# Combine, attention norm, weight folding and features as one chunk-by-chunk stage

### What does this kernel compute?

```python
x = x + gb * _L0_ffn_ref(h, ...)             # first experts: y = cw0 * out_a + cw1 * out_b
h = _layernorm(x, axis=-1) * (1 + ca) + sa   # attention norm of layer 1
# _L1_attn_ref, x.shape = (4, 512, 128), H = 16, DH = 64, M = 32
dd = jnp.einsum('bhnd,md->bhnm', dn * data, P)
diag = (jnp.sum(data * data, axis=-1) * 0.5 * dn * dn)[..., None]
mx = jnp.max(dd, axis=-1, keepdims=True) if is_query else jnp.max(dd)
return ratio * (jnp.exp(dd - diag - mx) + EPS)
```

### What was edited?

The tail of `moe("f0")` is left out there (`keep=cw0` hands over the weights of the combination), and `layernorm("a1")`, `attention_weights` and `features` are replaced by one unrolled stage `front`. In it chunk 0 is combined, normed and split ahead of the tiles; the pieces of the chunks behind it stand between the tiles of earlier chunks. The norm's last step is on VectorE. `loads1` goes to `attention()`, and `sel` shrinks from 32 to 16 rows.

```diff
-        sel = sb("sel", [96, 32, P], BF16)
+        sel = sb("sel", [96, NS, P], BF16)
...
-                    for c in range(NC):
+                    for c in range(0 if keep else NC):
                         for k in range(2):
                             part = y_rows[k * T + c * CH:k * T + (c + 1) * CH]
...
-        with ExitStack() as aw:
-            layernorm("a1", 1, 0, 1, beside=attention_weights(aw))
-        rq.close()
...
-        def features():
+        def front(y_rows, cw):
...
+                norm = ChunkNorm("a1", 1, 0, 1, ctx, MEAN, VAR, ring=1)
...
+                    for c in range(NC):
+                        for k in range(2):
+                            part = y_rows[k * T + c * CH:k * T + (c + 1) * CH]
+                            sp.dma_start(yb[:, k, c * TPC:(c + 1) * TPC, :],
+                                         part.rearrange("(t p) d -> p t d", p=P)).then_inc(y_loaded[c], 16)
+                        if c == 0:
+                            sp.wait_ge(zero_ready, 1)
+                            sp.dma_start(pt2[0:DH, 0:M], a["pt"]).then_inc(s_pt, 16)
+                            sp.dma_start(pt2[DH:P, M:2 * M], a["pt"]).then_inc(s_pt, 16)
...
+                    turn_results(0)
+                    pe.wait_ge(x0_added, 1)
+                    norm.mean(pe, 0)
+                    turn_results(1)
+                    norm.variance(pe, 0)
+                    pe.wait_ge(x0_added, 2)
+                    norm.mean(pe, 1)
+                    pe.wait_ge(wp_split, 2)
+                    pe.wait_ge(w_low_ready, 2)
+                    for c in range(NC):
+                        for t in range(TPC):
+                            if t == 0:
+                                pe.wait_ge(hs_ready, c + 1)
+                            project(c, t, 0)
+                            if t == 2 and c + 2 < NC:
+
+                                pe.wait_ge(norm.log_ready, c + 2)
+                                turn_results(c + 2)
+                            project(c, t, 1)
+                            if t == 0:
+
+                                if c + 1 < NC:
+                                    pe.wait_ge(norm.centred, c + 2)
+                                turn_h(c)
+                            if t == 1 and c + 1 < NC:
+                                pe.wait_ge(hx_ready, c + 1)
+                                norm.variance(pe, c + 1)
+                            for s in range(2):
+                                features_of(c, t, s)
+                            if t == 3 and c + 2 < NC:
+                                pe.wait_ge(x0_added, c + 3)
+                                norm.mean(pe, c + 2)
...
+                    scale_results(0)
+                    scale_results(1)
+                    norm.square(act, 0)
+                    norm.root(act, 0)
+                    for c in range(NC):
                         for t in range(TPC):
+                            k = c * TPC + t
+                            square(k, 0)
+                            square(k, 1)
+                            if t == 0 and c + 1 < NC:
+                                norm.square(act, c + 1)
+                            if t == 1:
+                                act.wait_ge(hx_psum, c + 1)
+                                act.activation(hx[:, c * TPC:(c + 1) * TPC, :].rearrange("p t d -> p (t d)"),
+                                               bank(X_BANK), ACT.Copy).then_inc(hx_ready, 1)
+                            if k > 0:
+                                exponentials(k - 1)
+                            if t == 1 and c + 1 < NC:
+                                norm.root(act, c + 1)
+                            if t == 0 and c + 2 < NC:
+                                scale_results(c + 2)
+                    exponentials(NT - 1)
...
+                    def split(c):
+                        pool.wait_ge(norm.h_ready, c + 1)
+                        pool.tensor_tensor(hs_high[:, c % HS, :], h[:, toks(c)], one, ALU.mult).then_inc(hs_step, 1)
+                        pool.wait_ge(hs_step, c)
+                        pool.tensor_tensor(hs_low[:, c % HS, :], h[:, toks(c)], hs_high[:, c % HS, :].bitcast(F32),
+                                           ALU.subtract).then_inc(hs_ready, 1)
+
+                    for c in range(NC):
                         for t in range(TPC):
+                            k = c * TPC + t
                             for s in range(2):
+                                pool.wait_ge(sq_ready[s], k + 1)
+                                if k > 0:
+                                    pool.wait_ge(dg_ready[s], k)
                                 pool.tensor_tensor(half[:, s], sq[:, s, :, 0:DH // 2], sq[:, s, :, DH // 2:DH],
                                                    ALU.add).then_inc(half_ready[s], 1)
+                            if t == 2 and c + 1 < NC:
+                                split(c + 1)
 
...
+                    def add_results(c):
+                        dve.wait_ge(y_loaded[c], 32)
+                        for t in range(c * TPC, (c + 1) * TPC):
+                            dve.wait_ge(z_scaled, t + 1)
+                            dve.scalar_tensor_tensor(z[:, t % RZ, :], yb[:, 1, t, :], cw[:, 1, t:t + 1], z[:, t % RZ, :],
+                                                     ALU.mult, ALU.add).then_inc(z_ready, 1)
+
+                    def add_x(c):
+                        dve.wait_ge(zt_psum, (c + 1) * TPC)
+                        dve.scalar_tensor_tensor(x[:, toks(c)], bank(ZT(c)), mod[:, 0, 5:6], x[:, toks(c)],
+                                                 ALU.mult, ALU.add).then_inc(x0_added, 1)
+
+                    def scale_h(c):
+                        norm.norm(dve, c)
+                        dve.wait_ge(norm.normed, c + 1)
+                        dve.tensor_scalar(h[:, toks(c)], norm.xc[:, 0, :], norm.scale, norm.shift,
+                                          ALU.mult, ALU.add).then_inc(norm.h_ready, 1)
+
...
+                    for b, w2 in enumerate((wk2, wq2)):
+                        dve.wait_ge(s_wkq[b], 16)
+                        dve.tensor_copy(w2[0][:], wqk[b][:]).then_inc(w_high_ready, 1)
+                    for b in range(2):
+                        dve.wait_ge(wp_psum, b + 1)
+                        dve.tensor_scalar(wp[:, b, :], bank(b), DN, None, ALU.mult).then_inc(wp_ready, 1)
+                    dve.wait_ge(wp_ready, 2)
+                    for b, w2 in enumerate((wkp2, wqp2)):
+                        dve.tensor_copy(w2[0][:], wp[:, b, :]).then_inc(wp_high, 1)
+                    for b, w2 in enumerate((wkp2, wqp2)):
+                        dve.wait_ge(wp_high, b + 1)
+                        dve.tensor_tensor(w2[1][:], wp[:, b, :], w2[0][:].bitcast(F32),
+                                          ALU.subtract).then_inc(wp_split, 1)
+                    dve.wait_ge(s_rest, 48)
+                    dve.tensor_tensor(ga_bo[:], mod[:, 1, 2:3], bo[:], ALU.mult)
+
+                    add_results(0)
+                    add_x(0)
+                    add_results(1)
+                    norm.centre(dve, 0)
+                    add_x(1)
+                    scale_h(0)
+                    dve.wait_ge(norm.h_ready, 1)
+                    dve.tensor_copy(hs_high[:, 0, :], h[:, toks(0)]).then_inc(hs_step0, 1)
+                    dve.wait_ge(hs_step0, 1)
+                    dve.tensor_tensor(hs_low[:, 0, :], h[:, toks(0)], hs_high[:, 0, :].bitcast(F32),
+                                      ALU.subtract).then_inc(hs_ready, 1)
+                    norm.centre(dve, 1)
+                    for c in range(NC):
                         for t in range(TPC):
+                            tile(c * TPC + t)
+                            if t == 0 and c + 2 < NC:
+                                add_results(c + 2)
+                            if t == 1 and c + 1 < NC:
+                                scale_h(c + 1)
+                            if t == 1 and c + 2 < NC:
+                                add_x(c + 2)
+                            if t == 2 and c + 2 < NC:
+                                norm.centre(dve, c + 2)
 
...
                 @block.sync
                 def _(sp):
+                    issue(sp, loads1)
                     for c in range(NC):
                         out_rows.store(sp, c)
```

More of the change, by code:

```diff
@@ L90, in build @@
         lg = sb("lg", [P, NT, NE])
+        cw0 = sb("cw0", [P, 2, NT])
         before_less_one = sb("before_less_one", [P, P], BF16)
@@ L305, in moe @@
         def moe(tag, layer, width, den_eps, with_bias, gate_col, w1, w3, w2, weights_loaded, n_weights,
-                loads=(), store=None, given=None):
+                loads=(), store=None, given=None, keep=None):
             ctx = ExitStack()
@@ L346, in moe @@
                 ob = sb(f"ob_{tag}", [P, NB, P], on=ctx)
-                yb = sb(f"yb_{tag}", [P, 2, NT, P], on=ctx)
-                z = sb(f"z_{tag}", [P, RT, P], on=ctx)
```

(187 more changed lines are left out.)

38 lines of the change are left out of this document (9 added, 29 removed).

### Where does the old version spend its time?

The page is one execution under the profiler, slowest core; times in us unless marked ns, Lnnn a source line. Parts: engine busy times, 40 slices in busy tenths (PEclk is TensorE's granted clock), DMA queues, the critical chain, the costliest instruction groups (busy, mean ns, idle before and its releaser), DMA issues. The chain is left out here.

```text
span 796.9 us, 8281 instructions
## 1 busy us (share of the span) xinstructions
PE 561.2 (70%) x2238; PEld 347.8 (44%) x2238; DVE 519.4 (65%) x834; ACT 351.3 (44%) x595; POOL 438.9 (55%) x348
## 2 busy tenths in 40 slices
PE   6681477775777677459999664999597832877772
PEld 3230122222222224337777433888357721766661
DVE  3574999999999973833443254899949746333333
ACT  4776544343443426223333245688653531322332
POOL 2065599898997981037777402787300002477770
PEclk9895689999999998569999957999797975899995
DMA  4000545433345317701111232200000010111115
GB/s 122 4 7 3 117 108 114 97 106 105 100 105 111 98 48 217 211 23 51 51 54 49 63 79 88 71 0 0 0 1 0 14 41 20 30 54 51 50 49 166
DMA packets 43975, 53.40 MB, mean 67 GB/s; under 512 B 6304, under 2 KB 28896, under 8 KB 43552
## 3 DMA queue, kind: packets, MB, share of 16 engines
q1 hardware_dynamic: 38944, 42.70, 19.6%
q0 software_dynamic: 4992, 10.23, 4.3%
HBM read 44.39 MB, written 8.52 MB: 66 GB/s over the span
## 5 line engine op out<-in xcount | busy, mean ns | idle before, releaser
L1084 PE MATMUL PS<-prod,ident 128*128 128x512 f32 x256 | 135.1, 658 | 37.3 <-POOL prod L1149 32.9
L1149 POOL TENSOR_TENSOR prod<-st,cs 128x1024 f32<-128x1024 f32 x64 | 149.0, 2351 | 17.5 <-DVE st L1188 17.5
L1188 DVE TENSOR_TENSOR_SCAN st<-PS,st,db 128x512 f32<-128x512 f32 x128 | 156.0, 1275 | 0.0
L1120 ACT ACTIVATE PS<-delta,a_neg 128x512 f32<-128x512 f32 x128 | 88.1, 691 | 113.9 <-DVE st L1188 113.9
L539 POOL DMA_INDIRECT xb_f<-h_rows_f,src_f x78 | 75.5, 968 | 60.6 <-DVE src_f L636 37.5
L446 PE MATMUL PS<-expert_w,xt_f 128*128 x312 | 103.3, 456 | 0.1
L547 POOL DMA_INDIRECT y_rows_f<-ob_f,dest_f x78 | 76.9, 985 | 47.6 <-DVE ob_f L663 29.3
L1084 PEld LDWEIGHTS PS<-prod,ident 128*128 128x128 f32 x256 | 50.2, 206 | 98.3 <-POOL prod L1149 51.0
L504 ACT ACTIVATE sg_f<-PS 128x352 f32<-128x352 f32 (+1 forms) x78 | 33.1, 424 | 118.4 <-PE PS L446 118.4
L658 DVE TENSOR_TENSOR hid_f<-sg_f,PS 128x352 f32<-128x352 f32 (+1 forms) x78 | 36.8, 472 | 73.3 <-PE PS L446 52.7
L446 PEld LDWEIGHTS PS<-expert_w,xt_f 128*128 128x128 f32 x312 | 55.9, 199 | 16.3 <-issue 2.8
(11 more groups left out here) (276 smaller groups left out, 1040.8 us busy)
## 6 DMA issues: line engine op xcount, KB each, us to landing
cs<-bc_rows SPq DMA_DIRECT2D x64, 256.0 KB, 3.5
bb<-bc_rows SPq DMA_DIRECT2D x20, 256.0 KB, 4.4
yb_f<-y_rows_f SPq DMA_DIRECT2D x16, 256.0 KB, 5.0
expert_w<-in_w SPq DMA_DIRECT2D x2, 1408.0 KB, 7.9
expert_w<-in_w SPq DMA_DIRECT2D x4, 512.0 KB, 9.4
h_rows_f<-rows_f SPq DMA_DIRECT2D x8, 256.0 KB, 2.3
expert_w<-in_w SPq DMA_DIRECT2D x2, 1024.0 KB, 5.9
xb_f<-h_rows_f,src_f POOLq DMA_INDIRECT x78, 2.5
```

Source lines behind the costliest of these rows:

```text
L1084: mm = pe.matmul(bank(Y_BANK + j), ident[:], prod[:, n % RP, j, :], start=(n == 0), stop=(n == NS - 1))
L1120: act.activation(bank(DA_BANK + (n % RA) * HV + j), delta[:, j, c * CH:(c + 1) * CH], ACT.Exp, scale=a_neg[:, j, n:n + 1]).then_inc(da_rea ...
L1149: pool.tensor_tensor(prod[:, n % RP], st[:, n], cs[:, n % RC, :].unsqueeze(1).broadcast_to([P, HV, CH]), ALU.mult).then_inc(prod_ready, 1)
L1188: dve.tensor_tensor_scan(st[:, n, j, :], bank(DA_BANK + (n % RA) * HV + j), db[:, n % RB, j, :], initial=st[:, n, j, CH - 1:CH], op0=ALU.m ...
```

### What were the times without the change?

| | us |
|---|---|
| median of 3 runs | 799.05 |
| the profiled execution | 798.74 |
| its span in the profile | 796.9 |
| TensorE busy | 561.2 (70%) |
| VectorE busy | 519.4 (65%) |
| ScalarE busy | 351.3 (44%) |
| GpSimd busy | 438.9 (55%) |
| TensorE matmuls of the stretch 492.5 to 500 us | 5.48 of 7.5 |
| TensorE matmuls of the stretch 573 to 640 us | 57.55 of 67 |

### What did the forecast say?

It took engines waiting on each other for 41.6 us before the first feature product, then nearly full VectorE and TensorE, as the limits. Terms: -13.8 + 8.5 + 1.5 = -3.8 us, giving 795 us, range 788 to 801.

### What happened to the run time?

The kernel now needs 0.79% more time.

| | before | after |
|---|---|---|
| median of 10 runs each, us | 798.16 | 804.55 |
| ratio, 95% interval | | 1.0079, 1.0057 to 1.0101 |
| span of the profiled execution, us | 796.9 | 803.5 |
| last scatter to first feature product, us | 41.64 | 34.73 |
| first product to end of the last `fq` (the last VectorE step of a tile), us ("the loop") | 75.54 | 90.32 |

The kernel got slower by 0.8%. The head did get shorter, by 6.9 us, half of what was forecast; the loop grew by 14.8 us, against a forecast of 10. Together these make +7.9 us between the last scatter and the end of the features. The rest of the two profiled spans differs by 1.3 us the other way, which is within the spread of single runs (802 to 808 us after).

What follows compares the result with a forecast made beforehand.

Steps and rivals of the forecast that it cites:

- VectorE is saturated, so the inserted pieces lengthen the loop by their own price, 8.5 us: Feature loop: combines, residual adds and norm steps moved onto VectorE, busy 67.44 of 73 us, add 8.5 us.
- Stalls and GpSimd beside SBUF-only operations may add 1.5 us: Feature loop: non-overlapping VectorE and TensorE extras, and GpSimd running beside VectorE's SBUF-only operations, may add 1.5 us.
- The first product comes 13.8 us earlier: Head before the loop: with only chunk 0 combined and normed first, the first feature product moves from 494.52 to about 480.7 us.
- Loads issue near 457 us: Head: scatter, boundary with barrier and y loads stay; loads issue near 457 us, the last scatter being at 452.88.
- The folding ends near 468: Head: the folding of the weights, ahead of the combine on VectorE, ends near 468 us.
- The last step, from the folding's end to the first product: Head: combining chunk 0 takes about 2.6 us, its norm and splitting about 10, so the first product comes at about 480.7.
- The strongest way to the other side: Loop: in-order queues of five engines interlock, twelve pieces each stall a microsecond or more; over 18 us growth, about 804 us; slower: 0.13.
- Unrolling gives back little; the expert load is off the path: New stage: unrolling gains little, and the moved expert load and smaller selector are off the path; no size given.

### Why was the prediction wrong?

The prediction was 795 us, 788 to 801, with 0.64 on faster. The kernel took 804.55 us against 798.16, a ratio of 1.0079 (1.0057 to 1.0101).

**The main cause.** The change takes the combine and the norm of the later chunks out of a stretch in which engines wait and puts them into a tile loop whose two slowest engines were nearly full (TensorE busy 70.94 and VectorE 64.76 of 74.85 us), where they cost more than the waiting that they save. Of the loop's growth 5.4 us are VectorE instructions of these pieces held up beside GpSimd's half sums. The loop, from the first feature product to the end of the last `fq`, grew from 75.54 to 90.32 us, the head ahead of it shrank from 41.64 to 34.73 us. With the inserted pieces left out the same unrolled loop took 74.74 us and the kernel 791.47, in one run.

**VectorE is saturated, so the inserted pieces lengthen the loop by their own price, 8.5 us: near in size, not shown as mechanism.** With GpSimd nearly idle in both kernels (its half sums narrowed to 128x16) the loop was 82.95 us with the pieces and 73.52 without, 9.4 us apart; VectorE was busy 7.8 us longer and not busy 1.6 us longer. But VectorE was not the fuller engine. The prediction read 67.44 us of VectorE against 66.29 of TensorE from a stretch that starts 5.5 us into the loop and ends 2.9 us after it; in the loop itself TensorE was busy 70.94 us and VectorE 64.76. TensorE's list alone gives the 9.4 us as well: 4.7 us more work and 4.8 us more not busy.

**"Stalls and GpSimd beside SBUF-only operations may add 1.5 us": this term was mis-sized.** It measured 7.0 us: 1.6 of more time not busy on VectorE, as above, and 5.4 from GpSimd. Narrowing GpSimd's half sums to 128x16, the rest of the sums left out, shortened the new loop by 7.4 us and that of the kernel before by 2.0. The prices were taken from rows of stages in which GpSimd was idle. Beside a half sum of 1.29 us, four weighed results took 2.43 and 3.17 us instead of 1.13, a multiply of the norm 1.25 to 1.72 instead of 0.6, a scaling 1.41 to 1.53 instead of 0.55. The warning stood in the trace before: in its loop a tensor operation of 16 columns with both inputs in SBUF (`mq`) took 402 ns, and 175 with the half sums narrowed.

**"The first product comes 13.8 us earlier": the term that failed most.** It came 6.9 us earlier, by two steps.
- "Loads issue near 457 us", 4.1 us after the last scatter: they issued 8.95 us after it, 4.8 us later. GpSimd's drain (the entry that closes its instruction list) of 7.64 us at the end of the experts' stage was not in the sum; in the kernel before it lay under the combine. Taking the combine out of that stage laid it bare: SyncE was done at 456.4 us and the stage ended at 461.6. This is read from the trace; no run takes the drain away.
- "The folding ends near 468", 11 us behind the first load: it ended 13.65 us behind it, 2.65 us later. Its 32 matmuls took 7.3 us instead of the 3.8 of before: TensorE had been idle for 13.4 us and was granted 0.50 of its clock, 1.2 GHz. Those 3.5 us are more than the 2.65; how the 11 us were made up the prediction doesn't say.
- The last step, from the folding's end to the first product, was forecast at 12.7 us and took 12.1.
- With the folding moved under the drain the first product came 26.7 us after the last scatter and the kernel took 795.55 us, ratio to before 0.9976 (0.9957 to 0.9996), though the drain stayed as bare and the loop nearly as long (89.27 us).

**The strongest way to the other side (the engines' queues wait for each other, each of the twelve pieces stalls one by a microsecond or more, 804 us): the time was met, by another mechanism for the most part.** The loop grew by 14.8 us and not over 18, and VectorE was not busy for 9.1 us of the loop after and 10.1 before: on it the growth is in the durations and the number of its own instructions. Some interlocking there was. TensorE waited for ScalarE's copy `hx` ahead of three variances, 5.0 us in all, with GpSimd's sums wide or narrow. Being as long in both, they don't explain the 5.4 us; how much of the 9.4 us hangs on them was not tried.

**"Unrolling gives back little; the expert load is off the path": unrolling as said,** 74.74 us without the pieces against 75.54. The move of the expert load and the smaller selector were not tried by themselves; the stages behind show no wait for the expert weights.

The sum put right: -13.82 + 4.83 + 2.65 - 0.57 for the head is -6.9, and 9.4 + 5.4 for the loop is 14.8; together +7.9 us for the stretch in the two traces. The spans of these traces differ by 6.6 us and the medians by 6.4; single runs of one kernel spread over 5 to 6 us, so the rest isn't explained further.

The Trainium skill, TensorE: Matmul & The Clock Gate, Part 1, says that the clock is either 1.2 or 2.4 GHz and that an idle engine falls to the lower one. The trace agrees: 0.50 from 463 to 489 us, behind an idle TensorE. The same 16 matmuls took 3.67 us there and 1.90 with the folding moved straight behind the last expert product, at a granted 1.00.

### What carries over to other kernels?

Work moved out of a stretch in which engines wait is not paid at its old price: price it where it lands. In this loop, whose two slowest engines were nearly full, the pieces cost 9.4 us with GpSimd nearly idle, more than their 7.8 us on VectorE, and 14.8 us with it at work. In these traces a VectorE instruction with both tensors in SBUF, or a `tensor_scalar` from SBUF to SBUF, that started during a GpSimd sum ended only after it. To see which engine is full, measure from the loop's first instruction to its last. And before a stage's tail is taken away, look at what it covers: here a drain that had cost nothing so far.

### What did the runs show that was not expected?

- GpSimd's drain at the end of a stage with indirect DMAs took 7.64 us behind the first experts in all six kernels (7640 to 7643 ns), whatever stood around it, and its scatters had landed 5 us before it ended. The drain that ends the features stage of after took 1.38 us and began with the last half sum, which takes 1.29. What the 7.64 us consist of was not tried.
- A waiting VectorE instruction is shown as busy: a multiply of one column beside GpSimd's `wk_low` is a row of 2.29 us. Busy shares hide this wait; the duration against that of the same shape elsewhere shows it.
